# A GNN kernel: moving the edge count of layer one from between two stages to the layer's start

### What does this kernel compute?

```python
def _nnconv(x, src, dst, edge_attr, w1, b1, w2, b2, root_w, root_b):
    h = jax.nn.relu(edge_attr @ w1 + b1)
    w_e = (h @ w2 + b2).reshape(-1, HID, HID)
    msg = jnp.einsum('eh,eho->eo', x[src], w_e)
    agg = jax.ops.segment_sum(msg, dst, num_segments=N_NODES)
    cnt = jax.ops.segment_sum(jnp.ones((msg.shape[0], 1), x.dtype), dst, num_segments=N_NODES)
    agg = agg / jnp.maximum(cnt, 1.0)
    return agg + x @ root_w + root_b

h = jax.nn.relu(x @ lin_in_w + lin_in_b)
for i in range(3):
    h = jax.nn.relu(_nnconv(h, src, dst, edge_attr, w1[i], b1[i], w2[i], b2[i], root_w[i], root_b[i]))
z = h @ lin_out_w + lin_out_b
d = jax.nn.relu(z @ dec_w1 + dec_b1)
return d @ dec_w2 + dec_b2          # added to x
```

### What does the change do?

The count is emitted once, ahead of the loop over the windows, in place of after the scatter of window 1 (the three-group stage). On each of the three engines it now comes behind the edge features of the first two segments and before the first masked slot. The count's code, its memory and the gathers are the same, and so are layers two and three.

```diff
-COUNT_AFTER = 1
@@ block.vector
                     dve.wait_ge(iota_set, 1)
+                    if counting:
+                        count_dve(dve)
                     for k, (first, end, ng) in enumerate(WINDOWS):
...
                         scatter_dve(dve, k, *spans[k])
-                        if counting and k == COUNT_AFTER:
-                            count_dve(dve)
@@ block.tensor
                         he_products(n)
+                    if counting:
+                        count_pe(pe)
                     for k, (first, end, ng) in enumerate(WINDOWS):
...
                         scatter_pe(pe, k, end, *spans[k])
-                        if counting and k == COUNT_AFTER:
-                            count_pe(pe)
@@ block.scalar
                         he_middle(n)
+                    if counting:
+                        count_act(act)
                     for k, (first, end, ng) in enumerate(WINDOWS):
...
                         scatter_act(act, k, *spans[k])
-                        if counting and k == COUNT_AFTER:
-                            count_act(act)
```

### Where does the old version spend its time?

How to read it: one execution, slowest core, us unless ns; L and a number is a source line. 1 busy time by engine, 2 the same in 40 slices (tenths; PEclk the granted TensorE clock), 3 DMA queues, 4 the chain that set the end, 5 groups by cost and what they waited for, 6 DMA issues and landing times. The chain is left out here.

```text
span 5969.3 us, 223106 instructions
## 1 busy us (share of the span) xinstructions
PE 4517.4 (76%) x98826; PEld 4202.0 (70%) x98826; DVE 4205.2 (70%) x5504; ACT 1348.1 (23%) x2283; POOL 4271.6 (72%) x4546
## 2 busy tenths in 40 slices
PE   4777778887876677777778787667777778887776
PEld 4777777776766577777777776557777777777765
DVE  7777767776765677777677776557777767776655
ACT  2222222222221222222222221122222222222212
POOL 5777776775777577777677777757777767776774
PEclk7887788887776778787888877768878787877777
DMA  2111111111111211111111111121111111111111
GB/s 71 29 29 29 30 30 32 34 34 26 35 35 33 52 29 29 30 29 32 28 34 33 32 34 31 31 51 29 30 30 29 30 27 34 33 34 33 35 33 42
DMA packets 276875, 200.42 MB, mean 34 GB/s; under 512 B 131475, under 2 KB 274182, under 8 KB 275462
## 3 DMA queue, kind: packets, MB, share of 16 engines
q0 software_dynamic: 144000, 110.88, 12.9%
q1 hardware_dynamic: 131974, 75.06, 4.6%
HBM read 179.17 MB, written 6.42 MB: 31 GB/s over the span
## 5 line engine op out<-in xcount | busy, mean ns | idle before, releaser
L854 POOL DMA_INDIRECT xg<-node_table,idx x4500 | 4254.3, 945 | 1529.3 <-issue 1348.9
L1222 PE MATMUL ps<-hp,work 128*128 128x33 bf16 x86688 | 2470.2, 185 | 1057.6 <-DVE work L1144 1000.2
L1222 PEld LDWEIGHTS ps<-hp,work 128*128 128x128 bf16 x86688 | 2403.7, 102 | 1194.3 <-issue 904.7
L1144 DVE TENSOR_TENSOR work<-xg,ps 128x1792 uint32<-128x1792 uint32 (+2 forms) x2016 | 3074.7, 1579 | 219.5 <-DMA xg<-node_table,idx 190.2
L1286 ACT COPY mk<-ps 128x462 f32<-128x462 f32 (+1 forms) x1128 | 929.1, 907 | 3174.6 <-PE ps L1222 3150.4
L1246 PE MATMUL ps<-mk,w 128*128 128x224 f32 (+2 forms) x5544 | 1015.8, 353 | 125.3 <-ACT mk L1286 125.3
L1246 PEld LDWEIGHTS ps<-mk,w 128*128 128x128 f32 x5544 | 983.2, 222 | 144.6 <-ACT mk L1286 67.9
L867 DVE SCALAR_TENSOR_TENSOR ps<-ps,hp 128x448 f32<-128x448 f32 x342 | 214.1, 626 | 883.3 <-ACT hp L1254 868.8
L1179 PE MATMUL ps<-w,ea 113*128 113x224 f32 x1368 | 438.1, 453 | 124.3 <-issue 62.7
L898 PE MATMUL ps<-key_oh,tab_pe 128*128 128x256 bf16 x3978 | 488.5, 286 | 40.1 <-DVE key_oh L889 38.3
L898 PEld LDWEIGHTS ps<-key_oh,tab_pe 128*128 128x128 bf16 x3978 | 405.5, 103 | 122.3 <-DVE key_oh L889 31.1
(11 more groups left out here) (137 smaller groups left out, 725.4 us busy)
## 6 DMA issues: line engine op xcount, KB each, us to landing
xg<-node_table,idx POOLq DMA_INDIRECT x4500
ea<-ea_t SPq DMA_DIRECT2D x342, 112.0 KB
keys<-key_rows SPq DMA_DIRECT2D x204, 64.0 KB
w<-w_b SPq DMA_DIRECT2D x3, 2112.0 KB, 15.1
idx<-src_t SPq DMA_DIRECT2D x337, 7.0 KB, 5.4
node_table<-mk SPq DMA_DIRECT2D x9, 384.0 KB, 2.5
local<-local_of_edge SPq DMA_DIRECT2D x2, 832.0 KB, 4.6
mk<-x_rows SPq DMA_DIRECT2D x1, 1664.0 KB, 6.3
```

What stands on the lines that cost most here:

```text
L854: nc.gpsimd.indirect_dma_start(out=xg[:, s * SUBS + q, t, :], out_offset=None, in_=table, in_offset=bass.IndirectOffsetOnAxis(ap=idx[:, s, ...
L1144: last = nc.vector.tensor_tensor(slot[:, a * SUB * w * PW:(a + 1) * SUB * w * PW].rearrange("p (t w c) -> p t w c", t=SUB, w=w), xg[:, n, ...
L1222: last = nc.tensor.matmul(ps[:, 2 * q + u // per, (u % per) * K1:(u % per + 1) * K1], xb[:, a, u, :], hp[:, s, b, q * SUB + t, :], start=m ...
```

### What were the times without the change?

| | |
|---|---|
| median of 3 runs | 5953.6 us (5951.37 to 5962.45) |
| profiled execution | 5971.1 us, span 5969.3 us |
| mean granted PE clock | 0.788 |
| PE busy | 4517.4 us (76%) |
| DVE busy | 4205.2 us (70%) |
| ACT busy | 1348.1 us (23%) |
| POOL busy | 4271.6 us (72%), of which gathers (L854) 4254.3 us, x4500, 945 ns each |
| POOL idle before gathers | 1529.3 us, of which issue 1348.9 us |
| DVE L1144 busy | 3074.7 us; idle before it 219.5 us, of which for gathers 190.2 us |

### What was expected?

It took the consumers to bound the four-group stage, the count the pause, and gathers the two-group stage. Terms -23.5 + 23.5 - 8.4 gave -8.4 us, from 5953.6 to 5945 us, range 5934 to 5957 us.

### What happened to the run time?

Change in run time: +0.48%.

The changed kernel takes 5994.8 us (median of 5 runs, 5978.6 to 5997.8) against 5955.6 us for the kernel before in the same series (5951.4 to 5964.6): a ratio of 1.0048, 95% interval 1.0032 to 1.0065. The forecast was 5945 us, a little faster; the kernel became slower by half a per cent.

A forecast was written before the change was run, and what follows sets the result against it.

The forecast's parts named there:

- the count's removal from the pause brings 23.5 us: Before the two-group stage: the count (1439.8 to 1463.3 us) delays POOL's restart; moving it brings the end forward 23.5 us.
- the pause: Ahead of the two-group stage: POOL stands still with a full ring for 37.5 us until DVE masks the next slot.
- the count at the start costs 23.5 us less the 8.4 us in which the consumers had waited for gathers: Layer one's start: the count delays the first mask about 23.5 us; gather waits in the first chunk absorb 8.4 us.
- the consumers (DVE, PE and ACT), and not POOL, set the pace of the four-group and three-group stages: Four-group stage: chunks come 72.6 us apart where POOL needs 70 us; three-group stage: the consumers' pace is close to POOL's.
- the 15.1 us would be carried through both stages unchanged: Four-group and three-group stages: the 15.1 us of start delay not absorbed by gather waits reach the pause unchanged.
- the ring: At the start: POOL goes on issuing, since its ring of 56 gathers at 1.25 us each lasts 70 us.
- -8.4: Whole kernel: the forecast change in us, the sum of -23.5, +23.5 and -8.4, so 8.4 us faster.
- The rival named in the prediction: At the start: PE's lower clock stretches the count to some 40 us, giving 5962 us; slower by over 0.2%: chance 0.10.

### Why was the prediction wrong?

**The main cause of the slowdown.** The change put the count's 429 TensorE instructions ahead of the loops of layer one's four-group and three-group stages, and so moved the code of these loops. In each of ten chunks of the four-group stage PE then stood still 30 matmuls behind the head of the loop, for 1.0 to 1.6 us, with all data at hand, and more often at some other fixed places: such gaps rose from 7.2 us (14 times) to 27.3 us (37 times), and the ten chunks took 744.3 us in place of 722.6. Four kernels show it. With the shift alone, by matmuls that delay the first chunk by 2.2 us, the kernel before had 22.5 us of gaps at the same places, its ten chunks took 740.6 us, and the kernel 5980.2 us against 5962.5. With the delay alone, 31 us of stores on DVE, the ten chunks took 717.9 us with 8.1 us of gaps, nearly as before. With 594 idle instructions more the changed kernel had 5.0 us of gaps, its ten chunks took 727.0 us, layer one ended 2.7 us later than before, and the kernel took 5961.0 us. With no count at all, but the shift, the ten chunks took 747.7 us.

**That the count's removal from the pause brings 23.5 us: right.** The changed kernel was 46.9 us behind ahead of the pause and 23.5 us behind it, 23.4 us gained; POOL's stand there fell from 37.5 to 13.7 us. The two-group stage, bound by gathers (DVE had waited 46.0 us for them there), kept the gain to the last chunk (23.7 us).

**That the count at the start costs 23.5 us less the 8.4 us in which the consumers had waited for gathers: right in kind, a little small.** It took 24.4 us there (74.7 to 99.1 us), 0.9 us more than in the pause. The first slot was masked 24.8 us later (100.6 against 75.8 us) and the first chunk ended 19.9 us later, where 15.1 had been forecast, so that 4.9 us were made up. No wait for gathers was left in the stage, so the 8.4 us were absorbed; 3.5 us of other waits that came in their place are not accounted for.

**That the consumers (DVE, PE and ACT), and not POOL, set the pace of the four-group and three-group stages: right in the main.** With the delay alone, 26.4 us at the end of the first chunk were still 21.7 us at the eleventh and 16.6 us at the nineteenth. This is why the count isn't hidden at the start, although POOL has a ring to fill. But some 10 us were made up on the way, in one execution whose granted clock was a little higher than before (0.81 against 0.80, then 0.84 against 0.83); how much of that is the clock's is open.

**That the 15.1 us would be carried through both stages unchanged: this step failed.** The delay grew by 21.8 us in the four-group stage and by 5.2 us in the three-group stage. The sum counted durations, waits and the ring, and took the time of a chunk, 72.6 us, as a property of its work. The kernels that differ only by a shift show that it is also one of where its code lies. With the measured terms, 19.9 + 21.8 + 5.2 - 23.4 is 23.5 us slower at the end of layer one, where -8.4 had been forecast.

**The rival named in the prediction**, a slow clock that stretches the count at the start to 40 us, did not occur: the count took 24.4 us. The time came out on that side for another reason.

**What the rows of the kernel before could have told.** Its three layers run the same four-group stage on data of the same size, yet ten chunks took 722.6, 727.4 and 740.8 us in layers one, two and three. Layer three had 23.0 us of issue gaps (PE stands still and waits for nothing that the profile shows), layer one 7.2: the first gap, of 1.7 to 2.2 us, came there behind the second product matmul of every chunk. So the kernel before showed already, in its own third layer, what another place of the code costs, some 18 us, and that layer one had a favourable place to lose.

**Why the place matters.** The traces show two things. First, the gaps lie on one grid. When PE's instructions are counted through the whole program, each loop body once, all 353 issue gaps of over 0.15 us at the product matmuls, in all six kernels and all three layers, fall at the same place, to within three instructions, of a count that starts anew every 256 (a grid line). Second, the jump back to the head took 3.3 to 4.0 us in the four-group loops, and the first instruction behind the next grid line started 3.0 to 3.6 us after the end of the jump, whether PE had 17 instructions to run up to that line (layer three before, reached after 1.2 us) or 65 (layer one after the change, reached after 1.8 us). The gap is what is left of that time when PE gets there. This reads as a wait for the next 256 instructions behind each jump.

The Trainium skill, page "Runtime: NRT & Kernel Launch", section "Instruction fetch mechanics", says that instructions come in blocks of 16 KiB, 256 instructions, fetched in sequence, and that a taken branch to a target outside the blocks held forces a fetch. By that rule, the trace agrees: in the kernel before the instruction queue moved 14.19 MB in 866 packets, 16.4 KB each. The section also calls the cost of passing from block to block mostly hidden; in these loops it was not, and the measurement decides.

So the first gap depends on how far the first grid line lies behind the head of the loop. The shift of 429 explains the change: 238 less 429, with 256 added, is 65, and 1023 is one short of four times 256, so that the old places came back. The extra instructions in layer one also moved layers two and three, which gives four more places. Instructions are counted from the first one behind the chunk's last matmuls:

| four-group stage of | first grid line behind the head, instructions | gap there, us (times) | all issue gaps, us | ten chunks, us |
|---|---|---|---|---|
| before, layer three | 17 | 1.7 to 2.2 (10) | 23.0 | 740.8 |
| change, layer one | 65 | 1.0 to 1.6 (10) | 27.3 | 744.3 |
| change and 594 more, layer two | 87 | 0.7 to 1.3 (10) | 19.6 | 747.1 |
| before and 428 more, layer three | 101 | 0.6 to 1.1 (10) | 12.5 | 734.3 |
| before, layer two | 169 | 0.2 to 0.5 (4) | 5.4 | 727.4 |
| change and 594 more, layer three | 191 | none | 2.4 | 727.6 |
| before, layer one | 238 | none | 7.2 | 722.6 |
| before and 428 more, layer two | 253 | none | 3.5 | 723.5 |

The shifts by 428 and 594 in layers two and three are no multiples of 256, and all four stages came out as the count puts them: a gap at 87 and at 101 instructions, none at 191 and 253. Why only some of the later grid lines have a gap, and only in some chunks, is not explained.

**What stays open.** The three-group stage is slower as well with the shift (553 to 555 us for its eight chunks and the pause ahead of them, against 543 to 548). The three kernels with the shift had a gap of 0.7 to 1.4 us there, 13 or 14 matmuls behind the head in each of seven chunks (6.2 us in all after the change), and the three others had none at that place; this is about the 5.2 us by which the delay grew, but stages without such gaps also differ by up to 14 us between executions (542 to 556 us in layer three). The medians moved by 39 us and the two profiled executions by 27; the difference is within the spread between executions, 19 us within the changed kernel's five runs, and no cause for it is claimed.

### What carries over to other kernels?

Before a block of code is moved within a kernel whose loops hold thousands of instructions, look at the waits on "issue" of the engine with the longest loop body, by place in the iteration: gaps that return at the same instruction in each pass belong to the code's position, and any insertion ahead of the loop redraws them. A kernel that runs the same stage more than once, like the three layers here, shows for nothing what that can cost. And when a move is judged, shift the code alone (idle instructions in an idle spot) beside it; else a difference of half a per cent says nothing about the move itself: here the same move measured 1.0048 against the kernel before, and 0.9996 with 594 idle instructions in front. Look at each layer then, and not only at the whole: such a shift moves all later loops too, and here layer two lost 22.8 us by it and layer three won 25.8.

### What did the runs show of the hardware?

- In a loop whose body holds 1,426 matmuls and as many weight loads, PE stood still for 0.2 to 2.4 us at fixed instructions with all data at hand. In ten chunks of layer one of the changed kernel this was 27.3 us, and 5.0 us with its code 594 instructions further on.
- All 353 of these gaps lie, to within three instructions, on one grid of 256 instructions. The jump back took 3.3 to 4.0 us in the four-group loops, and in the stages with a first gap in every chunk PE went on 2.9 to 3.8 us after its end.
- The loops of the two-group stages hold 1,714 instructions. In layer two of the kernel before, where the loop by this count touches seven blocks of the grid, the jump back took 0.21 to 0.24 us; in layers one and three, where it touches eight, 3.3 to 3.7 us. The stage took the same 488 to 489 us in all three, since gathers bound it.
- The size of the first gap fell with its distance from the head of the loop: 1.6 to 2.4 us at 17 instructions, 1.0 to 1.7 us at 65, 0.7 to 1.3 us at 87, 0.6 to 1.1 us at 101, at most 0.5 us at 169, none at 191 and beyond.
- 594 instructions of no use, added to a kernel, made it faster by 34 us in the medians (5961.0 against 5994.8), though they held up the first edge features of layer one by 7.3 us.
- The count took 24.4 us beside gathers that were being issued and 23.5 us with POOL at rest, and a gather's issue stayed at a median of 944 ns: in this kernel the two hardly disturbed each other.
